# Row maxima of a windowed attention: three chunks instead of six ahead of the late rows entry, and a lead of 34 instead of 37

### What is the reference?

```python
def _L1_attn_ref(x, w_qkv, w_out, q_gamma, k_gamma):
    ...
    q_idx = jnp.arange(n)[:, None] + (kv_len - n)
    k_idx = jnp.arange(kv_len)[None, :]
    mask = (q_idx >= k_idx) & (q_idx - k_idx <= WINDOW)       # WINDOW = 1024, n = 2048
    scores = jnp.einsum('bhqd,bhkd->bhqk', q, k) / np.sqrt(HD)  # 16 heads, HD = 32
    scores = jnp.where(mask[None, None, :, :], scores, NEG)
    attn = jax.nn.softmax(scores, axis=-1)
    out = jnp.einsum('bhqk,bhkd->bhqd', attn, v)
    out = out.transpose(0, 2, 1, 3).reshape(b, n, H)
    return jnp.einsum('bnh,hm->bnm', out, w_out)
```

### What was edited?

After a unit's last chunk, three chunks of the next unit stand in the list ahead of its rows entry instead of six. The lead over an even spread is 34 entries instead of 37, and the start of the first turn is 14 entries instead of 17.

```diff
-    LEAD = 37
+    LEAD = 34
...
         for u in range(2 * NB):
             chunks = [(u, "chunk", h, m, c, k0, k1) for h in range(2)
                       for m, (qt, cuts) in enumerate(plans[u % NB].maxima) for c, (k0, k1) in enumerate(cuts)]
-            sequence += chunks[:6] + late + chunks[6:]
+            sequence += chunks[:3] + late + chunks[3:]
             late = [(u, "rows", 0)]
         sequence += late
...
             def upto(p):
                 even = LEAD + round(SEQ * work[p + 1] / work[-1])
 
-                return min(even, 17 + 8 * (p + 1)) if isinstance(i, int) and i == 0 else even
+                return min(even, 14 + 8 * (p + 1)) if isinstance(i, int) and i == 0 else even
```

### Where does the old version spend its time?

The page is one execution under the profiler, slowest core; times in us unless marked ns, Lnnn a source line. Parts: engine busy times, 40 slices in busy tenths (PEclk is TensorE's granted clock), DMA queues, the critical chain, the costliest instruction groups (busy, mean ns, idle before and its releaser), DMA issues. The chain is left out here.

```text
span 1761.4 us, 23187 instructions
## 1 busy us (share of the span) xinstructions
PE 1566.8 (89%) x7008; PEld 1077.2 (61%) x7008; DVE 1020.5 (58%) x2725; ACT 706.1 (40%) x1176; POOL 429.3 (24%) x650
## 2 busy tenths in 40 slices
PE   5998999998998887599948899999999885899898
PEld 4887888886656765377734445555555544646484
DVE  5453666665453334389866776666667855486121
ACT  5533566565542223223313445555554552015110
POOL 0001777775001222123211111212221222130000
PEclk9999999999999998799967899999999997999999
DMA  4002221220001222445579043144124006434200
GB/s 162 1 1 78 100 98 66 98 92 22 24 24 49 78 72 88 124 144 168 156 202 304 4 105 69 44 109 105 43 68 106 10 12 211 158 111 192 83 13 12
DMA packets 101160, 158.73 MB, mean 90 GB/s; under 512 B 12740, under 2 KB 63684, under 8 KB 93512
## 3 DMA queue, kind: packets, MB, share of 16 engines
q1 hardware_dynamic: 96840, 147.87, 27.5%
q0 software_dynamic: 1920, 5.51, 1.1%
q10 hardware_dynamic: 2304, 4.20, 0.6%
HBM read 114.67 MB, written 42.87 MB: 89 GB/s over the span
## 5 line engine op out<-in xcount | busy, mean ns | idle before, releaser
L1758 ACT ACTIVATE l_pt<-banks 128x1024 f32<-128x1024 f32 (+3 forms) x288 | 218.0, 809 | 183.3 <-PE banks L1641 182.6
L1827 DVE CUSTOM_DVE_ANT_0 l_cutoff<-banks,l_edges 128x384 f32<-128x384 f32 (+3 forms) x384 | 202.6, 542 | 107.3 <-issue 103.8
L1621 PE MATMUL banks<-l_k,l_q 96*128 96x384 f32 (+3 forms) x592 | 189.4, 397 | 48.5 <-DMA l_k<-layer_qk 17.9
L1678 PE MATMUL banks<-l_pt,l_v 128*64 128x512 f32 (+3 forms) x1152 | 225.7, 514 | 1.3 <-POOL l_pt L1733 1.3
L1621 PEld LDWEIGHTS banks<-l_k,l_q 96*128 96x128 f32 x592 | 103.0, 198 | 140.3 <-DVE l_mx L1827 50.6
L696 POOL TENSOR_TENSOR ex_hl<-ex_h,ex_hh 128x512 fp32r<-128x512 f32 x128 | 164.9, 1293 | 83.2 <-ACT ex_hh L664 82.8
L1732 POOL TENSOR_TENSOR l_turn<-l_before 128x2 f32<-128x2 f32 x192 | 39.4, 205 | 438.3 <-ACT l_pt L1758 432.8
L1830 DVE TENSOR_REDUCE l_mx<-banks 128x1 f32<-128x384 f32 (+1 forms) x208 | 113.2, 544 | 46.3 <-PE banks L1621 46.0
L730 DVE SCALAR_TENSOR_TENSOR ex_rw<-banks,ex_wb 128x512 f32<-128x512 f32 x128 | 88.5, 691 | 85.9 <-PE banks L75 85.8
L1641 PE MATMUL banks<-l_q,l_k 98*128 98x512 f32 (+3 forms) x576 | 133.8, 355 | 2.2 <-ACT l_q L1777 1.4
L1678 PEld LDWEIGHTS banks<-l_pt,l_v 128*64 128x64 f32 x1152 | 70.9, 139 | 105.5 <-issue 92.7
(11 more groups left out here) (390 smaller groups left out, 3200.9 us busy)
## 6 DMA issues: line engine op xcount, KB each, us to landing
ex_wb<-gates_by_expert SPq DMA_DIRECT2D x16, 1024.0 KB, 4.6
l_q<-layer_qk SPq DMA_DIRECT2D x21, 512.0 KB, 6.8
l_k<-layer_qk SPq DMA_DIRECT2D x21, 512.0 KB, 13.1
layer_v<-qkv_vs SPq DMA_DIRECT2D x16, 512.0 KB, 4.6
layer_qk<-qkv_yh SPq DMA_DIRECT2D x32, 256.0 KB, 2.9
layer_qk<-qkv_yl SPq DMA_DIRECT2D x32, 256.0 KB, 3.4
l_v<-layer_v SPq DMA_DIRECT2D x8, 1024.0 KB, 17.0
ex_ws<-ew_in SPq DMA_DIRECT2D x16, 384.0 KB, 5.1
```

The source lines that it names most:

```text
L1621: pe.matmul(out, q[0:K3, par, h, qt * P:(qt + 1) * P], k[0:K3, par, h, k0 * P:k1 * P], start=True, stop=True).then_inc(a_mm, 1)
L1678: last = pe.matmul(bank[h * 2 * HD:(h + 1) * 2 * HD, (qa - b * BT) * P:(qz + 1 - b * BT) * P], v[:, par, kt, h, :], pt[:, step_part(b, j), ...
L1758: act.activation(pt[:, step_part(b, j), :, 0:width], G.banks[:, 2 * slot:2 * slot + 2, 0:width], ACT.Exp, scale=scale).then_inc(p_done, 1)
L1827: dve.tensor_tensor_reduce(cutoff[:, n % 4, 0:width], G.ps[5 + n % MB][:, 0:width], masked, 1.0, NEG, ALU.add, ALU.max, mx[:, h, m, c:c + ...
```

### How fast was the old version?

| | |
|---|---|
| median of 3 runs | 1762.96 us (1757.97 to 1763.1) |
| profiled execution, own time | 1763.1 us |
| its span | 1761.4 us |
| TensorE matmul, busy | 1566.8 us (89%) |
| VectorE, busy | 1020.5 us (58%) |
| ScalarE, busy | 706.1 us (40%) |
| mean granted TensorE clock | 0.949 |
| first chunk of `stage_attend1` | at 911.7 us |
| last rows entry | at 1428.7 us |

### What happened to the run time?

Change in run time: +0.59%.

| | before | after |
|---|---|---|
| median | 1761.57 us (20 runs, 1756.12 to 1771.25) | 1772.6 us (20 runs, 1765.46 to 1777.37) |
| profiled execution, own time and span | 1763.1, 1761.4 us | 1764.92, 1763.2 us |
| its mean granted clock | 0.949 | 0.950 |
| first chunk of `stage_attend1` | 911.7 us | 907.9 us |
| last copy of `l_ob` by ScalarE in the stage | 1451.8 us | 1457.3 us |

The kernel is slower: ratio 1.0059, with a 95% interval of 1.0045 to 1.0074. The profiled execution of after took 1764.92 us, 8 us less than its median and only 1.8 us more than that of before. Against the trace of before it gained 7.5 us outside the changed stage: the stage begins 3.8 us earlier, although nothing ahead of it differs, and what follows it took 305.9 us instead of 309.6. Inside the stage, after took 9.3 us more, not far from the 11 us between the medians.

A forecast was written before the change was run, and what follows sets the result against it. TensorE was taken to bound the loop; 1.4 us gained at the beginning minus 0.8 us returned gives 0.6 us, perhaps 1.5 with the slow clock, of 1763 us. Forecast 1761.5 us, range 1755.5 to 1768.

The forecast's parts named there:

- Every rows entry keeps its place against the scores: In the stage's loop, lead and list move by the same three places, so each entry stays placed against scores needing it.
- The last three chunks end nearer the stage's end: Near the stage's end, the three chunks come back in the loop, costing 0.8 us less what falls into idle time.
- The shorter beginning: At the stage's beginning, three fewer chunks bring the first rows entry, ScalarE's copies and first scores forward by 1.4 us.
- The strongest way to slower: At most of 32 rows entries, negation and copies make one long wait, 0.25 us each: 8 us, 1769 us.
- The rows entries' waits for negation: In the loop, VectorE's negation stands one chunk ahead instead of four; the present wait is small, 2.5 us in five cases.
- The 7.4 us of waits for reductions: In the loop, all waits of the rows entries' weight loads for VectorE's reductions were put at 7.4 us.
- the loop's sum: TensorE sets the loop's time, busy 126.8 of 132 us mid-stage at full 2.4 GHz; only the beginning runs at 1.2 GHz.

### Why was the prediction wrong?

The main cause: lowering the lead from 37 to 34 moves the last chunk of the eighth unit of each turn one pair of steps later, to right ahead of that unit's rows entry. TensorE then stands still at the entry while VectorE reduces and negates, 1.4 to 1.6 us in three turns and 3.5 us in the last, where a block of 3.3 us of other work, the ranking of the tokens for the routed block, stands in VectorE's queue ahead of the reductions: 8.2 us in four waits, where the kernel before had 0.9 us. As ratios to the kernel before: lead 36, which already takes that chunk over to the later pair, measured 1.0047; with lead 34 kept and only these four entries mended (the ranking block behind the reductions, the rows entry behind the products with `v`) it was 1.0010; the change as made measured 1.0059.

- **"Every rows entry keeps its place against the scores", since list and lead move by the same three places: wrong for the eighth, and this is the step that failed.** Seven of a turn's eight rows entries have the next unit's chunks ahead of them, so three chunks fewer there and three places less lead cancel. The eighth stands at the end of the list, with nothing between it and its own last chunk. It came three places later, and those places crossed from one pair of steps into the next. The distance to the scores stayed ample: in the whole stage they waited 1.4 us for ScalarE's copies of the rows, after as before. What was lost was the 1.5 us of products that had stood between chunk and entry.
- **The last three chunks end nearer the stage's end, at 0.8 us: the wrong price.** What they meet there was not looked at: VectorE's queue held 3.3 us of ranking work, issued between the same two pairs. The Trainium skill, "TensorE: Matmul & The Clock Gate", in the table that opens the page, calls the queues of VectorE, ScalarE and GpSimd strict FIFO; the trace agrees, with a reduction of 0.55 us starting at 1429.69 us, behind ranking work that began at 1426.44, for a chunk that TensorE had issued at 1426.99.
- **The shorter beginning, three chunks fewer ahead of the first rows entry, 1.4 us: right, a little small.** From the first chunk to the first scores it is 9.26 us after (907.90 to 917.16) and 11.00 before (911.72 to 922.72), 1.7 us less.
- **The strongest way to slower, one long wait for negation and copies at most of the 32 rows entries, 1769 us: the direction and the kind of wait were right, the place was not.** With the new list and the new start but lead 37, the kernel took 0.9974 of the time before. Few long waits made the loss, not many short ones.
- **The rows entries' waits for negation were read as small, 2.5 us in five cases, and as if they would stay.** The 7.4 us of waits for reductions, which the prediction gave to the weight loads, are of matmuls and weight loads together; 2.5 us of them are one wait of the matmuls. The small waits measured how well the old phase hid VectorE's work, not how much of that work there was. A reduction and the three steps of negation take over 1 us, and all of it shows when the matmuls that hid it move away.
- **The clock was left out of the loop's sum, as if only the stage's beginning ran below full speed.** In the trace of before it had already fallen inside the loop, to 0.50 from 1007.5 to 1015 us and to 0.52 from 1342.5 to 1345 us. In after, behind the wait of 3.5 us it was 0.58, 0.50 and 0.55 in three stretches of 2.5 us, so at 1.2 GHz, the lower of the two levels, most of the time; the products and the scores behind it took 2.29 and 1.54 us, where the kernel before took 1.51 and 0.90. The same page of the Trainium skill, in Part 1, says that "the default state is throttled, and activity releases the throttle"; the trace agrees in kind. Over all runs with a recorded clock the median is 0.946 after (34 runs) and 0.949 before (49 runs). Estimated from that, with half speed as the low level, some 12 us more were spent at it, which costs up to 6 us where TensorE sets the pace.

Together, in the two traces, the windows of the whole stage, first before, then after (start and end, length, then busy time and instructions of matmuls, weight loads, VectorE, ScalarE and GpSimd, then the granted clock, and the DMA's share and GB/s):

```profile
911.70:1452.40 540.70, 499.92 (x2496) 278.72 (x2496) 365.17 (x1577) 272.05 (x385) 107.79 (x384) 0.95 0.33 86
```
```profile
907.90:1457.90 550.00, 505.98 (x2496) 281.00 (x2496) 363.70 (x1577) 272.14 (x385) 107.97 (x384) 0.94 0.33 85
```

Of the 9.3 us more, TensorE's matmuls were idle for 3.2 us and busy for 6.1 us, with the same 2496 instructions. The idle time grew by less than the 7.3 us at the four entries, chiefly because the chunks waited less for VectorE's reductions, 18.2 us instead of 21.8. The busy time fits the lower clock: the three stretches behind the wait of 3.5 us alone are worth 3.4 us, an estimate from their 0.58, 0.50 and 0.55. The runs put more of the loss outside the clock: where the mean granted clock was 0.945 to 0.947, the 8 runs of the kernel before took 1764.7 us on average and the 17 of after 1772.6, so at like clock 7.9 of the 11 us remain.

What stays open is how large the clock's share is, and how it splits between the wait near the end and places that fell in some executions and not in others. One such place is in the last turn's third unit. In the trace of after the chunk right behind a rows entry waits there for reductions that stand behind another ranking block, and 8.3 us at the low level follow:

```profile
1361.23 0.58 PE L1621 MATMUL banks<-l_k,l_q 96*128 96x256 f32 x1 [1.87 <-DVE l_mx L1827]
```
```profile
1361.60:1369.90 8.30, 8.20 (x26) 4.01 (x26) 2.05 (x15) 2.20 (x5) 1.65 (x6) 0.50 0.00 0
```

In the kernel before the chunk behind the same rows entry waited 1.28 us and the clock stayed at 1.00; in the changed kernel with only the last ranking block moved it waited 1.87 us too, and the clock stayed at 1.00. The kernel with lead 34 and the four entries mended is still at 1.0010, against 0.9974 with lead 37 and the same list. In its trace the chunk at that place waited 1.86 us, with a low clock behind it, and all chunks together waited 8.0 us for ScalarE's copies of the rows instead of 3.1. Both may account for the rest; they were seen in traces, not tried by themselves.

### To carry to other kernels

When a schedule is a list walked at a rate, an edit of the rate moves every entry, also the ones at the list's ends, where an edit of the list does not compensate it: write out which group each producer and its consumer fall in, before and after, and mind those that cross a group's border. A small measured wait says that its cause is hidden, not that it is small; look at what hides it. And before work is put later in an engine's queue, read what else that queue holds there: here one block of 3.3 us lengthened one wait of TensorE from 1.4 us to 3.5, and the clock fell behind it.

### What did the runs show of the hardware?

- A wait of 3.5 us in a stretch that had been at the full clock was followed by some 7 us at about 0.5; after a wait of 2.9 us in the kernel with lead 36 the clock was 0.79 and then 0.53 in stretches of 2.5 us. Behind shorter waits it went both ways. It stayed at 1.00 behind the waits of 1.43 and 1.60 us at the eighth unit's entries in the first two turns of after, and behind the one of 1.38 us near the end in the kernel with only the last ranking block moved. It was 0.76 and then 0.56 behind a wait of 1.62 us in that same kernel, and 0.79 and then 0.52 behind one of 1.41 us, at 1339.91 us, in the kernel before. So the length of a wait did not by itself tell whether the clock fell.
- The same program spread by nearly 1%, along with the mean granted clock: 34 runs of the changed kernel go from 1762.58 us at 0.953 to 1778.85 us at 0.943. A single trace of each kernel, compared by its span, would have shown 1.8 us of difference where the medians differ by 11.
